# TensorE's program in two attention stages written as hardware loops instead of straight code

### What is the reference?

```
def _L0_xattn_ref(query, key, value, w_q, w_k, w_v, w_o):      # 16 heads of 64
    q, k, v = heads(query @ w_q), heads(key @ w_k), heads(value @ w_v)
    attn = softmax(q k^T * 64 ** -0.5)
    return (attn v) @ w_o
def _L1_xattn_ref(...):                                         # 16 heads of 8, biases, mask
    ...
x = x + tanh(g_xattn[0]) * _L0_xattn_ref(_layernorm(x), ctx_1024, ctx_1024, ...)
x = x + tanh(g_ffn[0])   * _L0_ffn_ref(_layernorm(x), ...)
x = x + tanh(g_xattn[1]) * _L1_xattn_ref(_layernorm(x), ctx_1024, ctx_1024, mask, ...)
x = x + tanh(g_ffn[1])   * _L1_ffn_ref(_layernorm(x), ...)      # 8 experts, two used
return x
```

### Which lines change?

The middle steps of TensorE's program are written as loops. In the first attention 28 steps become seven turns of a loop of four steps; in the second, sets 1 to 4 become two turns of a loop of two sets, by the function with which the other engines loop over the same sets. Semaphore values and places in tensors that were constants become expressions of the loop's index.

```diff
@@ -1022,8 +1022,9 @@
                 turn_peak(0)
                 pe.wait_ge(blanks_ready, 3)
                 step(0, 0, 32, first=True)
-                for b in range(1, B - 3):
-                    step(b, b % 2, 16 * (b // 2) + 32)
+                with pe.Fori(0, QUADS) as i:
+                    for j in range(1, 5):
+                        step(4 * i + j, j % 2, 32 * i + 16 * (j // 2) + 32)
                 step(B - 3, 1, 16 * (B // 2), after=2)
                 step(B - 2, 0, after=1)
                 step(B - 1, 1, after=0)
@@ -1738,12 +1739,7 @@
                     for g in range(G - 1):
                         mask_scores(0, 0, 0, g)
                     project_q(1)
-                    run(0, 0, 1, 1, first=True)
-                    for s in range(1, SETS - 3):
-                        run(s, s % 2, s // 2 + 1, (s + 1) // 2 + 1)
-                    run(SETS - 3, 1, SETS // 2 - 1, SETS // 2)
-                    run(SETS - 2, 0, SETS // 2, SETS // 2, more=1)
-                    run(SETS - 1, 1, SETS // 2, 0, more=0)
+                    sets_in(pe, run)
                     times_v(B - 1, T - 1, 1, 3)
                     turn_o(B - 1, None)
                     output(B - 1)
```

### What does the profiler show before the change?

The page is one execution under the profiler, slowest core; times in us unless marked ns, Lnnn a source line. Parts: engine busy times, 40 slices in busy tenths (PEclk is TensorE's granted clock), DMA queues, the critical chain, the costliest instruction groups (busy, mean ns, idle before and its releaser), DMA issues. The chain is left out here.

```text
span 1014.6 us, 35946 instructions
## 1 busy us (share of the span) xinstructions
PE 892.8 (88%) x13140; PEld 641.4 (63%) x13185; DVE 795.1 (78%) x2015; ACT 646.6 (64%) x1275; POOL 578.1 (57%) x874
## 2 busy tenths in 40 slices
PE   0559999999999999685599999998499999999997
PEld 0448888888888888463255555554256666666665
DVE  4689999999999999565488888876277778777765
ACT  2338787877878788453277777776266666656664
POOL 3354556656556565617167777777355455555554
PEclk9979999999999999988599999999599999999999
DMA  8430000000000000000000000000000000000000
GB/s 209 134 97 16 14 12 19 13 13 16 16 13 16 16 13 8 1 2 1 17 17 18 17 18 17 18 17 2 1 2 12 12 2 10 10 1 9 10 12 11
DMA packets 36900, 21.86 MB, mean 22 GB/s; under 512 B 20470, under 2 KB 32300, under 8 KB 36780
## 3 DMA queue, kind: packets, MB, share of 16 engines
q1 hardware_dynamic: 35116, 18.85, 7.1%
q10 hardware_dynamic: 1664, 1.25, 0.5%
HBM read 12.74 MB, written 2.10 MB: 15 GB/s over the span
## 5 line engine op out<-in xcount | busy, mean ns | idle before, releaser
L1827 POOL TENSOR_TENSOR g_s<-g,g_s 128x512 f16<-128x512 f32 x128 | 145.7, 1160 | 141.6 <-ACT g_s L1860 141.6
L631 POOL TENSOR_TENSOR prob_lo<-prob,prob_hi 128x512 f16<-128x512 f32 x128 | 147.2, 1161 | 128.2 <-ACT prob_hi L679 125.9
L1368 POOL TENSOR_TENSOR pr_lo<-pr,pr_hi 128x512 f16<-128x512 f32 x128 | 144.2, 1159 | 65.8 <-ACT pr_hi L1435 65.8
L1959 DVE SCALAR_TENSOR_TENSOR g<-bank,cols,silu 128x512 f32<-128x512 f32 x128 | 94.0, 748 | 42.7 <-ACT silu L1853 21.9
L1853 ACT ACTIVATE silu<-bank,cols 128x512 f32<-128x512 f32 x128 | 86.9, 685 | 59.9 <-PE bank L117 58.7
L1434 ACT ACTIVATE pr<-bank 128x512 f32<-128x512 f32 x128 | 80.2, 627 | 35.6 <-PE bank L1656 35.6
L1860 ACT ACTIVATE g_s<-g 128x512 f16<-128x512 f32 x128 | 79.8, 628 | 33.0 <-DVE g L1959 20.9
L115 PE MATMUL bank<-zT,up 128*128 128x512 f16 x256 | 98.3, 384 | 0.0
L117 PE MATMUL bank<-zT,up 128*128 128x512 f16 x256 | 98.0, 383 | 0.0
L116 PE MATMUL bank<-zT,up 128*128 128x512 f16 x256 | 98.0, 383 | 0.0
L1969 DVE SCALAR_TENSOR_TENSOR acc<-bank,gate,acc 128x128 f32<-128x128 f32 x256 | 72.0, 344 | 27.5 <-PE bank L117 26.9
(11 more groups left out here) (292 smaller groups left out, 3287.6 us busy)
## 6 DMA issues: line engine op xcount, KB each, us to landing
ctx_in<-ctx SPq DMA_DIRECT2D x32, 64.0 KB, 1.8
ctxT<-xcT SPq DMA_DIRECT2D x32, 64.0 KB, 2.0
q_slots<-q_all SPq DMA_DIRECT2D x32, 64.0 KB, 1.9
x_out<-acc SPq DMA_DIRECT2D x8, 256.0 KB, 2.3
w_s<-L_ffn_W SPq DMA_DIRECT2D x1, 1024.0 KB, 10.6
k_groups<-k_all SPq DMA_DIRECT2D x32, 32.0 KB, 1.9
wq_s<-L_xattn_w_q SPq DMA_DIRECT2D x1, 512.0 KB, 4.0
wk_s<-L_xattn_w_k SPq DMA_DIRECT2D x1, 512.0 KB, 5.1
```

Source lines behind the costliest of these rows:

```text
L631: pool.tensor_tensor(prob_lo[:, par, :], prob[:, par, :], prob_hi[:, par, :], ALU.subtract).then_inc(problo_done, 1)
L1368: pool.tensor_tensor(pr_lo[:, g, :], pr[:, g, :], pr_hi[:, g, :], ALU.subtract).then_inc(c_lo, 1)
L1827: pool.tensor_tensor(g_s[:, e % 2, c, 1, :], g32[:, c, :], g_s[:, e % 2, c, 0, :], ALU.subtract).then_inc(g_lo, 1)
L1959: dve.scalar_tensor_tensor(out=g32[:, c, :], in0=H3B[c][:, :], scalar=b3_col[:, C * e + c:C * e + c + 1], in1=silu[:, c, :], op0=ALU.add, ...
```

### How fast was the old version?

| | |
|---|---|
| median of 3 runs | 1016.38 us (1016.25 to 1021.29) |
| profiled execution: its own time, and its span | 1016.38 us, 1014.6 us |
| TensorE matmul busy | 892.8 us (88%), 13140 instructions |
| TensorE weight load busy | 641.4 us (63%), 13185 |
| VectorE busy | 795.1 us (78%) |
| ScalarE busy | 646.6 us (64%) |
| GpSimd busy | 578.1 us (57%) |
| DMA queues of kind instruction | 95 packets, 1.56 MB; 25 packets, 0.20 MB |

### Faster or slower?

New time over old: 1.0357, so slower.

The changed kernel takes 1054.2 us (median of 4 runs, 1053.16 to 1056.99) against 1017.72 us of the kernel before beside it: a ratio of 1.0357, 95% interval 1.0322 to 1.0394, or 36 us more. The profiled execution has a span of 1054.3 us, against 1014.6.

A forecast was written before the change was run, and what follows sets the result against it. TensorE was taken to set the pace in both attentions. First-attention register work of 18 us, 0.5 us for branches back and 2.5 us in the second attention gave +21 us, stated as 1036 us, between 1020 and 1058.

The forecast's parts named there:

- What bounds the stages: Both attentions: TensorE sets the pace, busy 44.00 of 44.00 us in the first and 158.58 of 170 in the second.
- The jump back: Seven branches back in the loops, 208 ns each, behind long runs of full matmuls: 1.5 us if none hides, 0.5 counted.
- The register instructions: First attention: 9 exposed counts of 36 ns in each of two stretches per step, 0.65 us times 28 steps, 18 us.
- The second attention's register share: Second attention: 16 of 32 steps loop, with some slack, at 0.15 us per step, 2.5 us.
- The strongest way to the other outcome: Attention: queue's lead covers the register work as in the expert stage; nothing changes, 1017 us; chance within 0.5% 0.15.

### Why was the prediction right on the direction and wrong on the cause?

The forecast was 1036 us, between 1020 and 1058, and the kernel takes 1054.2 against 1017.7 before: slower, and inside the range, but the sum was put together from the wrong parts, and that the total came near is luck. What the change costs is, for the most part, the fetch of a loop body that TensorE no longer holds when it jumps back to it: 28 of the 36 us came back when that fetch was avoided.

**What bounds the stages: held.** The forecast was that TensorE sets the pace in both attentions, so that what its queue loses is lost to the kernel. The first attention grew by 27.1 us, the second by 10.2, and the other stages took as long as before.

**The jump back: the step that failed.** The forecast took 208 ns for a branch from the expert stage's loop, laid it behind a run of full matmuls, and counted 0.5 us for all. A row of another loop was carried over without asking whether the two bodies are alike. They aren't: a turn of the expert stage's loop has 1,335 instructions in TensorE's records, one of the first attention's about 1,847, and one of the second's 1,720. The two long ones took 3.3 to 3.9 us per jump, the short one 0.21, and so did the attention's own loop once it was cut to two steps, 929 instructions. The run of 0.055 us matmuls ahead of the jump did not hide 3.5 us: 2.6 to 3.1 us remain as idle time, 17.5 us over the six jumps of the first attention, and 4.1 us and then 0.95 us around the one jump of the second. Three of the six were followed by a stretch at half clock, and a turn with one is about 1.5 us longer (49.4 against 47.9 us), so 4.5 us more. With the 4.7 us that the register instructions took in straight code this is 26.7 of the first attention's 27.1 us. In the second, 5.0 us of idle and 2.7 us that were left with the jump hinted leave some 2.5 to 3 us of its 10.2 (0.55 us of idle stand in both), and TensorE was granted half clock there from 618 to 626 us; that this remainder is the price of the clock is an estimate. With one prefetch hint per turn and nothing else changed, the branch went from 3512 to 228 ns and 28 us of the 36 came back. That is the main cause, and its size.

The instruction packets show the wait itself. At each of the seven long jumps one packet of 16 KB begins 0.9 to 1.1 us after the branch does, and the branch ends 1.3 to 1.5 us after that packet is there. At the short bodies and with the hint no packet was fetched from turn to turn.

The Trainium skill ("Runtime: NRT & Kernel Launch", section "Instruction fetch mechanics") says that TensorE's instruction memory holds 2048 instructions, that it is refilled in sequence in blocks of 256, and that a taken branch to code outside the current window of two such pages waits for a fetch. The 3.5 us at the long bodies agree with the wait. The window of two pages, 512 instructions, does not agree: bodies of 929 and 1,335 instructions were jumped back to in 0.21 us with no fetch, and with the hint one of about 1,847, so here the measurement decides. That body is shorter than 2048 instructions and still wasn't held without the hint. The traces point to the fetch running on past the loop's end and taking the place of its start: without the hint a seventh packet is fetched in the first turn of the first attention's loop, 3.2 us ahead of the jump, with it only six, and afterwards each turn fetches nine packets without the hint and none with it. That this overrun decides is argued and not shown by a run of its own, and the length between 1,335 and 1,720 at which it begins wasn't tried.

**The register instructions: right in kind, four to five times too large.** The forecast counted 9 exposed values in each of two stretches of a step at 36 ns, 0.65 us per step or 18 us. With the same register instructions in straight code and no jump, the stage took 4.7 us more in the trace, 0.17 us per step, and the kernel 3.5 us more. Two errors stand in the term. Values that several waits share are computed once: there are 45 such instructions per four steps, 11 a step, where the forecast had 18 exposed ones alone. And about half of their time hides: 11 at 32 ns, the median of the count values in the changed kernel, are an estimated 0.35 us, and the step grew by 0.17. Behind the value product, where the prediction saw the queue already late, the scores still follow at 0.13 us as before; the cost shows in one place in every step, where two turns and a value product follow one another, 0.55 us before and 0.75 with registers.

**The second attention's register share: held.** The forecast was 2.5 us; with the jump hinted the stage took 206.4 us against 203.7, 2.7 us longer. This is one trace on each side, and some of it is the 0.55 us still idle at the jump. Where the stage was left as straight code and only the first attention looped by four, it took 203.6.

**The strongest way to the other outcome**, that the queue's lead covers the register work and nothing changes, was near the truth for the registers (0.3%) and missed the same thing as the sum. Some 14 us too much in the register term and some 28 us too little in the term for the jumps left the rise about 15 us short, 21 us forecast and 36 measured. The forecast's own sum, 21 us on 1016.4, is 1037 and not 1036, which changes nothing.

### What carries over to other kernels?

Before straight code is folded into a loop, count the instructions of one body on the engine that sets the pace, weight loads included, and read the branch's row of a loop of that length, not of any loop. If a body is long, make it shorter or hint its jump back: here a body of two steps cost 0.45% against straight code and one of four 2.6%, while the changed kernel's two loops with hints cost 0.85%. Registers for semaphore counts cost 0.34% in the first attention, though TensorE is busy there throughout.

### What was not expected of the hardware?

- A loop can fetch more code than the straight program that it replaces: 110 packets of instructions against 95, and 47 with the hint.
- The hint's own row is 31 ns, and in the first attention it takes away the whole stall at the jump: the branch took 228 ns with it and 208 ns in loops that are short anyway. In its place 0.96 us of idle came up once, behind the loop's end.
- After nearly the same idle stretch TensorE was granted half clock behind three jumps (idle 2.98, 3.08 and 2.78 us) and full clock behind the other three (2.63, 3.13 and 2.86 us). With the first attention alone in a loop of four steps, half clock followed two of the six.
